# Writing out a quantised feed-forward network with a running maximum, and reordering TensorE and VectorE slots in a cross-attention

**Profile.** How to read it: one execution, slowest core, us unless ns; L and a number is a source line. 1 busy time by engine, 2 the same in 40 slices (tenths; PEclk the granted TensorE clock), 3 DMA queues, 4 the chain that set the end, 5 groups by cost and what they waited for, 6 DMA issues and landing times. The chain is left out here.

```text
span 3072.5 us, 74420 instructions
## 1 busy us (share of the span) xinstructions
PE 2578.0 (84%) x25425; PEld 2088.7 (68%) x25429; DVE 1726.8 (56%) x4329; ACT 1272.6 (41%) x3959; POOL 1022.8 (33%) x1320
## 2 busy tenths in 40 slices
PE   4998796376999999999764789989995996997796
PEld 3776785055677777777654667776884885776685
DVE  2555486654566666666566546664443894554434
ACT  2443343344444444444333345552452662443253
POOL 2000542035222232232324234444543452001654
PEclk8999897578999999999877989998997998997798
DMA  1000000003000000000200000011331000001333
GB/s 50 2 0 1 12 1 8 0 4 107 1 0 0 0 0 0 0 0 0 57 1 5 14 9 1 1 47 56 103 88 37 1 0 3 2 0 42 101 109 87
DMA packets 108175, 73.20 MB, mean 24 GB/s; under 512 B 19087, under 2 KB 101232, under 8 KB 107731
## 3 DMA queue, kind: packets, MB, share of 16 engines
q1 hardware_dynamic: 99795, 53.96, 6.2%
q0 software_dynamic: 8192, 16.79, 1.8%
HBM read 42.15 MB, written 28.57 MB: 23 GB/s over the span
## 5 line engine op out<-in xcount | busy, mean ns | idle before, releaser
L1520 POOL TENSOR_TENSOR l_xattn_probs<-l_xattn_probs,l_xattn_rsum 128x820 f32<-128x820 f32 x128 | 198.7, 1553 | 509.6 <-DVE l_xattn_rsum L1727 509.6
L1682 ACT ACTIVATE l_xattn_probs<-l_xattn_scores,l_xattn_neg_max 128x205 f32<-128x205 f32 x512 | 214.6, 431 | 169.5 <-DVE l_xattn_neg_max L1720 169.5
L1735 DVE COPY l_xattn_probs_t<-l_xattn_pt 103x512 f32<-103x512 f32 x256 | 175.4, 685 | 64.4 <-PE l_xattn_pt L1606 64.4
L2712 DVE TENSOR_TENSOR l_ffn_hidden<-l_ffn_silu,l_ffn_up 128x256 f32<-128x256 f32 x184 | 77.5, 421 | 184.4 <-ACT l_ffn_silu L2540 181.3
L1606 PE MATMUL l_xattn_pt<-ident,l_xattn_probs 128*103 128x128 f32 x1024 | 167.0, 286 | 4.5 <-DVE l_xattn_probs_t L1735 2.9
L1606 PEld LDWEIGHTS l_xattn_pt<-ident,l_xattn_probs 128*103 128x103 f32 x1024 | 127.0, 168 | 43.7 <-issue 43.4
L2540 ACT ACTIVATE l_ffn_silu<-l_ffn_gate 128x256 f32<-128x256 f32 x184 | 70.7, 384 | 195.5 <-PE l_ffn_up L2451 195.5
L2352 POOL DMA_INDIRECT mix_in<-l_ffn_tokens,l_ffn_row_of x128 | 123.2, 962 | 85.3 <-DVE l_ffn_row_of L2619 47.8
L1720 DVE TENSOR_REDUCE l_xattn_neg_max<-l_xattn_scores 128x4 f32<-128x820 f32 x128 | 129.3, 1010 | 38.7 <-PE l_xattn_scores L1592 38.4
L1623 PEld LDWEIGHTS l_xattn_o<-l_xattn_probs_t,l_xattn_v 103*64 103x64 f32 x2048 | 109.2, 136 | 60.3 <-issue 55.9
L1623 PE MATMUL l_xattn_o<-l_xattn_probs_t,l_xattn_v 103*64 103x128 f32 x2048 | 140.1, 279 | 0.7 <-DVE l_xattn_heads_out_t L1743 0.7
(11 more groups left out here) (746 smaller groups left out, 7185.1 us busy)
## 6 DMA issues: line engine op xcount, KB each, us to landing
mix_out<-l_ffn_sorted SPq DMA_DIRECT2D x20, 512.0 KB, 3.3
l_ffn_sorted<-mix_in SPq DMA_DIRECT2D x12, 512.0 KB, 5.5
mix_in<-zeros SPq DMA_DIRECT2D x10, 512.0 KB, 5.3
l_ffn_sorted<-mix_in SPq DMA_DIRECT2D x8, 448.0 KB, 6.8
mix_in<-l_ffn_tokens,l_ffn_row_of POOLq DMA_INDIRECT x128, 2.2
l_ffn_sorted<-mix_in SPq DMA_DIRECT2D x8, 256.0 KB, 2.9
mix_out<-l_ffn_sorted SPq DMA_DIRECT2D x8, 192.0 KB, 2.0
out<-x_tokens SPq DMA_DIRECT2D x2, 640.0 KB, 4.4
```

The lines of the kernel that those rows point to most:

```text
L1520: nc.gpsimd.tensor_tensor(P[:, u, :, 0:NK], P[:, u, :, 0:NK], rsum[:, u, :].unsqueeze(2).to_broadcast([128, 4, NK]), ALU.mult) \
L1682: last = nc.scalar.activation(P[:, u, hh, 0:NK], S_ps[:, u % 2, eo, jj * NK:(jj + 1) * NK], ACT.Exp, bias=nmax[:, u % 2, eo, jj:jj + 1], a ...
L1735: nc.vector.tensor_copy(PT[:, u % 2, pair, :], PT_ps[0:KH, :]).then_inc(turned_copied.sem, 1)
```

**Old kernel.**

| what | where | us |
|---|---|---|
| median of three runs | whole kernel | 3072.87 |
| the profiled execution's own time | whole kernel | 3074.3 |
| its span, granted clock 0.911 of full | whole kernel | 3072.5 |
| cross-attention of layer 1, 1000 to 1500 us: TensorE busy, clock 1.00 | of 500 | 492.74 |
| the same stretch: VectorE, ScalarE busy | of 500 | 312.08, 215.80 |
| copy of the turned probabilities, mean | L1735 | 0.685 |
| copy of the weighted values, one | L1743 | 0.42 |
| idle of the weight load queue before the scores', the turns' and the weighting's weights | 1024, 1024 and 2048 loads | 60.3, 43.7, 60.3 |
| layer 0 feed-forward, up part: three passes that quantise | L3704, L3708, L3712, 8 each | 3.8, 3.4, 3.4 |
| up part: SiLU on ScalarE, and table loads in that line | L3695, 24 and 4 | 16.1, 5.1 |
| down part: second pass, its idle before; scaling of the result, its idle before | L3808, L3815, 8 each | 7.7, 1.2; 6.0, 7.3 |

**Reference program.**

```
def quant(v, clip):                  # one scale for the whole tensor
    scale = sigmoid(clip) * max(abs(v)) / 127
    return clip_(round(v / scale), -128, 127) * scale
xq = quant(xn, clip_x)
h  = silu(xq @ wq_gate.T) * (xq @ wq_up.T)      # 352 hidden units
x  = x + quant(h, clip_down) @ wq_down.T        # needs max(abs(h)) over all tokens first
```

```
kv_in = concat(norm(ctx), norm(x))               # 77 + 128 tokens
q, k, v = norm(x) @ Wq, kv_in @ Wk, kv_in @ Wv
p = softmax(q @ k.T / 8)                         # per head, 128 x 205
x = x + concat_heads(p @ v) @ Wo
```

**Change tried.** In the feed-forward network the hardware loops are written out. ScalarE takes over the last quantising pass of the up part, and the third chunk of each tile goes over ScalarE (a scaled copy) and GpSimd (the product). Four pairs of PSUM banks replace two, and VectorE takes the absolute maximum of each tile inside the loop (`highest`), with one small maximum at the end, in place of one maximum over all hidden values. The down part has three input buffers and four PSUM banks. The PSUM banks of the weights are now given back before the up part begins.

In the cross-attention TensorE's slot becomes scores, weighting, turn, projection, turn, projections. VectorE's slot becomes reciprocals of the slot before, maxima, copy of the weighted values (now three slots behind, not four), and then the copies of turned probabilities and values.

The diff, cut to its core (most of the rest is indentation):

```diff
@@ -1630,19 +1630,17 @@
                 def slot(t, s, u):
                     mine = groups[u] if has(t, 1) else ()
                     two, three = earlier(t, s, u, 2), earlier(t, s, u, 3)
+                    if has(t, 0):
+                        scores(t, s, u)
+                    if live(three):
+                        weigh(*three)
                     if live(two):
                         turn(two[0], two[2], 0)
                     for i in mine[:1]:
                         project(t + 1, 1 - s, i)
-                    if has(t, 0):
-                        scores(t, s, u)
                     if live(two):
                         turn(two[0], two[2], 1)
-                    for i in mine[1:2]:
-                        project(t + 1, 1 - s, i)
-                    if live(three):
-                        weigh(*three)
-                    for i in mine[2:]:
+                    for i in mine[1:]:
                         project(t + 1, 1 - s, i)
                     if u == 3 and has(t, -1):
                         output(t - 1, 1 - s)
@@ -1753,17 +1751,17 @@
 
                 def slot(t, s, u):
                     mine = groups[u] if has(t, 1) else ()
-                    one, two, four = (earlier(t, s, u, lag) for lag in (1, 2, 4))
-                    if live(four):
-                        o_copy(*four)
+                    one, two, three = (earlier(t, s, u, lag) for lag in (1, 2, 3))
+                    if live(one):
+                        invert(one[0], one[2])
+                    if has(t, 0):
+                        maxima(t, u)
+                    if live(three):
+                        o_copy(*three)
                     if live(two):
                         copy_turned(two[0], two[2], 0)
-                    if live(one):
-                        invert(one[0], one[2])
                     for i in mine[:1]:
                         v_copy(t + 1, 1 - s, i)
-                    if has(t, 0):
-                        maxima(t, u)
                     if live(two):
                         copy_turned(two[0], two[2], 1)
...
                     for i in mine[1:]:
 ...
+        with Scope(nc, "l0_weights") as ws:
+            w_ps = [ws.ps(f"w_t{i}", [128, 512]) for i in range(3)]
 ...
+        highest = sc.sb("highest", [128, N])
         with Scope(nc, "l0_up") as up:
             qa = up.sb("rounded", [128, 2, 512])
             xq = up.sb("x_whole", [128, 2, 512], BF16)
-            sg = up.sb("silu", [128, 2, 512])
-            gu = [[up.ps(f"{n}{i}", [128, 512]) for n in ("gate", "up")] for i in range(2)]
-            rounded, clipped_, whole = (up.counter(n) for n in ("rounded", "clipped", "whole"))
-            filled, silu_done, h_done = (up.counter(n, 3) for n in ("filled", "silu_done", "h_done"))
-
-            def pairs(eng, body):
-                with eng.Fori(0, N // 2) as it:
-                    for s in range(2):
-                        body(it * 2 + s, s)
+            sg = up.sb("silu", [128, 4, 512])
+            su = up.sb("up_scaled", [128, 2, 512])
+            gu = [[up.ps(f"{n}{i}", [128, 512]) for n in ("gate", "up")] for i in range(4)]
+            rounded, clipped_, whole, filled, silu_done, h_done, up_copied, third_done, raised = (
+                up.semaphore(n) for n in ("rounded", "clipped", "whole", "filled", "silu_done", "h_done", "up_copied",
+                                          "third_done", "highest_made"))
             up.begin()
 ...
                 @block.scalar
                 def _(act):
+                    def make_whole(t):
+                        act.wait_ge(clipped_, t + 1)
+                        if t >= 2:
+                            act.wait_ge(filled, 3 * t - 3)
+                        nc.scalar.activation(xq[:, t % 2, :], qa[:, t % 2, :], ACT.Copy, bias=-MAGIC).then_inc(whole, 1)
+
+                    make_whole(0)
+                    make_whole(1)
+                    for k in range(3 * N):
+                        t, i = divmod(k, 3)
+                        act.wait_ge(filled, k + 1)
+                        if k >= 4:
+                            before_t, before_i = divmod(k - 4, 3)
+                            if before_i < 2:
+                                act.wait_ge(h_done, 2 * before_t + before_i + 1)
                             else:
+                                act.wait_ge(third_done, before_t + 1)
+                        nc.scalar.activation(sg[:, k % 4, :], gu[k % 4][0][:, :], ACT.Silu, scale=both[:, i:i + 1]) \
+                            .then_inc(silu_done, 1)
+                        if i == 2:
+                            if t >= 2:
+                                act.wait_ge(third_done, t - 1)
+                            nc.scalar.activation(su[:, t % 2, :], gu[k % 4][1][:, :], ACT.Copy, scale=both[:, 5:6]) \
+                                .then_inc(up_copied, 1)
+                            if t + 2 < N:
+                                make_whole(t + 2)
 
                 @block.vector
                 def _(dve):
-                    def quantize(t, s):
-                        filled.wait_steps(dve, t if isinstance(t, int) and t < 1 else t - 1)
-                        settle(dve, up.passed)
 ...
-                        clipped_.wait(dve, t, 1)
-                        settle(dve, up.passed)
-                        nc.vector.tensor_scalar(xq[:, s, :], qa[:, s, :], MAGIC, None, ALU.subtract) \
-                            .then_inc(whole.sem, 1)
 ...
-        with nc.Block() as block:
-            @block.gpsimd
-            def _(pool):
-                pool.wait_ge(scaled, 3)
-                nc.gpsimd.partition_all_reduce(amax[:, 1:2], mx[:, 0:1], 128, REDUCE_MAX) \
-                    .then_inc(all_max, 1)
-
-            @block.vector
-            def _(dve):
 ...
-                nc.vector.tensor_reduce(mx[:, 1:4], hid[:, :, :], AX.X, ALU.max, apply_absolute_value=True) \
-                    .then_inc(scaled, 1)
-                dve.wait_ge(scaled, 2)
-                nc.vector.tensor_reduce(mx[:, 0:1], mx[:, 1:4], AX.X, ALU.max).then_inc(scaled, 1)
 ...
+                    def quantize(t):
+                        if t >= 2:
+                            dve.wait_ge(whole, t - 1)
+                        nc.vector.tensor_scalar(qa[:, t % 2, :], c["nT"][:, t * 512:(t + 1) * 512], inv_scale[:, 0:1], QMAX,
+                                                ALU.mult, ALU.min).then_inc(rounded, 1)
+                        dve.wait_ge(rounded, t + 1)
+                        nc.vector.tensor_scalar(qa[:, t % 2, :], qa[:, t % 2, :], -QMAX - 1, MAGIC, ALU.max, ALU.add) \
+                            .then_inc(clipped_, 1)
+
+                    quantize(0)
+                    quantize(1)
+                    def product(t, i):
+                        k = 3 * t + i
+                        dve.wait_ge(silu_done, k + 1)
+                        nc.vector.scalar_tensor_tensor(out=hid[:, i, t * 512:(t + 1) * 512], in0=gu[k % 4][1][:, :],
+                                                       scalar=both[:, 3 + i:4 + i], in1=sg[:, k % 4, :],
+                                                       op0=ALU.mult, op1=ALU.mult).then_inc(h_done, 1)
+
+                    def raise_highest(t):
+                        dve.wait_ge(h_done, 2 * t + 2)
+                        dve.wait_ge(third_done, t + 1)
+                        nc.vector.tensor_reduce(highest[:, t:t + 1], hid[:, :, t * 512:(t + 1) * 512], AX.XY, ALU.max,
+                                                apply_absolute_value=True).then_inc(raised, 1)
+
+                    for t in range(N):
+                        product(t, 0)
+                        if t + 2 < N:
+                            quantize(t + 2)
+                        product(t, 1)
+                        if t:
+                            raise_highest(t - 1)
+                    raise_highest(N - 1)
+                    dve.wait_ge(raised, N)
+                    nc.vector.tensor_reduce(mx[:, 0:1], highest[:, :], AX.X, ALU.max).then_inc(scaled, 1)
+                    dve.wait_ge(all_max, 2)
 ...
+                @block.gpsimd
+                def _(pool):
+                    for t in range(N):
+                        pool.wait_ge(silu_done, 3 * t + 3)
+                        pool.wait_ge(up_copied, t + 1)
+                        nc.gpsimd.tensor_tensor(hid[:, 2, t * 512:(t + 1) * 512], sg[:, (3 * t + 2) % 4, :], su[:, t % 2, :],
+                                                ALU.mult).then_inc(third_done, 1)
+                    pool.wait_ge(scaled, 2)
+                    nc.gpsimd.partition_all_reduce(amax[:, 1:2], mx[:, 0:1], 128, REDUCE_MAX).then_inc(all_max, 1)
 
         with Scope(nc, "l0_down") as dn:
-            qa = dn.sb("rounded", [128, 2, 3, 512])
-            hq = dn.sb("h_whole", [128, 2, 3, 512], BF16)
+            qa = dn.sb("rounded", [128, 3, 3, 512])
+            hq = dn.sb("h_whole", [128, 3, 3, 512], BF16)
```

(133 more changed lines are left out.)

136 lines of the change are left out of this document (23 added, 113 removed).

**Effect.** Slower: a run takes 1.7% more time than it did.

The changed kernel takes 3127.57 us (3126.6 to 3131.38, 4 runs) against 3073.49 us before; the ratio is 1.0174, with a 95% interval of 1.0156 to 1.0192. It is 54 us, 1.7%, slower.

What follows compares the result with a forecast made beforehand. The prediction took the cross-attention as bound by TensorE (22.2 us a tile, busy 98%) and the feed-forward up part by short buffers. 3073 - 37 (feed-forward) + 46 (cross-attention) = 3082 us, range 3035 to 3108.

Steps and rivals of the forecast that it cites:

- the term for the stalls: Layer 1 cross-attention: TensorE waits for the copy of turned probabilities, 1.0 to 1.3 us in two slots of four, 2.3 a tile.
- The feed-forward term: Feed-forward stage: up part with maximum from about 70 us to about 40, down part loses about 8 idle; 37 us gained.
- The links of the chain as listed: Cross-attention: from the projection's end through exponentials and reciprocals to the copy of turned probabilities, 5.1 us against 3.9 to 4.1 other work.
- The saved change of tile shape: Cross-attention, TensorE: score and weighting blocks side by side save one change per slot, 0.2 us each, 0.8 us a tile.
- the net of 1.5 us a tile: Cross-attention: stalls of 2.3 us a tile net of the 0.8 saved, for some 31 tiles: 46 us lost.
- The way to the other side: Cross-attention: chain fits in TensorE's slot, no stalls appear, saved shape changes give 25 us; the time ends at 3011 us.

**Why the prediction was wrong.**

The forecast was a small loss, 3082 us in a range of 3035 to 3108. It was 3127.57. The direction held, and so did the two mechanisms named for the cross-attention: reciprocals that hold up VectorE's list, and one change of tile shape fewer in each slot. What failed is the term for the stalls. It left out a second wait, the round trip through the PSUM bank that the two turns (transposes of the probabilities) of a slot share.

**The main cause.** With the new slot orders the cross-attention of layer 1 makes TensorE wait between the two turns. With the feed-forward change alone the kernel took 3044.5 us, with the reordered slots too 3127.6: 83 us. Two parts of it were separated. First, VectorE puts the reciprocals at the head of the slot; they wait for exponentials that ScalarE holds behind the copy of the second projection. With VectorE's old order 49 us came back (3078.6 us), with ScalarE's copies moved behind its exponentials 51 us (3076.6). Second, the round trip of turn, copy and turn takes 1.70 us, and with the scores moved out only the turn and one projection fill it, 1.2 to 1.4 us. A second projection put there, in the kernel with VectorE's old order, gave back another 39.5 us (3039.2).

**Where a tile's time goes.** Count each block of matmuls from its first start to the first start of the next block, in 25 tiles from the middle of the stage. A wait is what a block takes above the same block in a kernel where nothing waits there. The projection behind a turn that has waited starts 0.49 us after it and not 0.44; this is the fourth column.

| kernel, us a tile | tile | waits for copies of turned probabilities: before the second turn of slots 0 to 3, if not said otherwise | behind late turns | rest |
|---|---|---|---|---|
| before, and feed-forward change alone | 22.43 | 0 | 0 | 22.43 |
| changed | 25.15 | 0.31, 1.44, 1.20, 0.32 | 0.22 | 21.67 |
| VectorE's old order | 23.45 | 0.31, 0.48, 0.32, 0.32; 0.13 in the weighting | 0.22 | 21.67 |
| ScalarE's copies behind its exponentials | 23.32 | 0.31, 0.48, 0.32, 0.32 | 0.22 | 21.67 |
| VectorE's old order, two projections between the turns | 22.17 | 0.50 in the weighting | 0 | 21.67 |
| scores and weighting both between the turns | 22.30 | 0.58 before the first turn of slot 3 | 0.05 | 21.67 |

In the kernel before no wait could be told apart in this stretch. The changed kernel's tile is 2.72 us longer: 3.49 us of waits less 0.77 us saved.

**The feed-forward term, forecast 37 us gained.** The range given for it was 30 to 43; its two parts, 30 and 8, add to 38. In its stage it was 35.0: 26.0 in the up part with the maximum (forecast 30), 8.2 in the down part (forecast 8), 0.8 ahead of them. The product loop was bound by VectorE as forecast, 3.8 us a tile (26.7 us from the first to the last of eight partial maxima) against 4.1. Four table loads of 1.28 us became one, since the loop had one in each iteration. The Trainium skill ("ScalarE: Activation LUTs", section "What ACT_TABLE_LOAD costs") gives 1283 ns a load, and the traces agree to the digit. In the whole kernel the gain is 29.3 us; 4.6 of the missing 5.7 lie in layer 3's attention, where TensorE's full clock was granted later in the work (that attention spans 155.0 us in place of 150.4).

**The stalls, forecast 1.0 to 1.3 us in two slots of four, 2.3 us a tile.** This is the step that failed: they cost 3.49 us a tile. The two long stalls came where they were forecast. The links of the chain as listed add to 4.98 us, not 5.1; the trace has 5.17 us against 3.93 us of other work, an idle time of 1.24 us in one slot and of 1.00 in the next. By the starts of the matmuls they cost a little more, 1.44 and 1.20 us. But the other two slots were taken as free, and they are not: there the turns lie 1.7 us apart too, of which 0.31 and 0.32 us are loss, though the profile prints only 0.16 to 0.18 us as idle. The forecast had compared printed durations: a turn and a query projection are printed with 0.68 and 1.06 us, more than the 1.70 of the round trip, but by their starts they take 0.52 and 0.89. The last 0.22 us come behind the late turns, whose weights load only after the wait.

**The saved change of tile shape, forecast 0.8 us a tile gained.** This term held, at 0.77 us a tile, 24 us in the stage, and the waits hid it: without them all five kernels in which the weighting follows the scores come to the same 21.67 us. So the net of 1.5 us a tile (46 us) became 2.72 (84 us of the 85.3 that the stage lost), and the whole of the difference is in the stalls. (The 22.2 us taken for a tile before are 22.43 by the starts.) The shape change is real in the trace of the kernel before:

```profile
1102.81 0.68 PE L1606 MATMUL l_xattn_pt<-ident,l_xattn_probs 128*103 128x128 f32 x4
...
1103.22 0.28 PEld L1566 LDWEIGHTS l_xattn_proj<-l_xattn_wkv,l_xattn_tile 128*103 128x103 f32 x2
1103.33 1.02 PE L1566 MATMUL l_xattn_proj<-l_xattn_wkv,l_xattn_tile 128*103 128x512 f32 x2
...
1104.28 0.65 PEld L1592 LDWEIGHTS l_xattn_scores<-l_xattn_k_t,l_xattn_q_t 64*128 64x128 f32 x8 [0.78 <-issue]
1104.28 0.97 PE L1592 MATMUL l_xattn_scores<-l_xattn_k_t,l_xattn_q_t 64*128 64x205 f32 x8
```

The projection's load begins 0.27 us before the printed end of the turn. The scores have another tile shape (64 rows), and their load begins with their first matmul, 0.95 us after the projection's; where another projection follows, this one takes 0.86. The block behind a change loses nearly as much again: this turn, which follows the weighting, is 0.52 us ahead of its projection, and a turn with no change before it 0.44. By the Trainium skill ("TensorE: Matmul & The Clock Gate", section "Step-by-step: what each phase is for") loads are pulled ahead of running matmuls when the row groups do not conflict or the load goes to the background buffer, and this trace agrees for the turns and projections; at a change of tile shape no load ran ahead.

**The way to the other side** (chain fits, stalls fail to appear, 3011 us) did not come. With two projections between the turns, where 0.50 us of waits a tile are left, the kernel took 3039.2 us, and with scores and weighting both between the turns, where 0.64 are left, 3036.5. With none left, 29.3 us from the feed-forward network and 24 from the slots would make some 3020 us, an estimate from these measurements; no run shows it.

**What to carry to other kernels.**

Where a PSUM bank is handed back and forth between two engines, write down the round trip (here 1.7 us: work, signal, copy, signal) and check that between the two uses there is that much other work, in every slot; moving a block out from between them costs the difference even if every engine has idle time. An instruction that waits for a slow engine should not stand at the head of an in-order list, because all that stands behind it waits too: reciprocals of 0.17 us cost some 50 us here. Read a matmul block's cost from its first matmul to the first of the next block, not from its printed duration, and expect a short wait to cost more than its printed idle, as the weights behind it are no longer loaded ahead. A total can hide a gain: the saved shape changes were worth 24 us in a kernel that lost 54.

**What the runs showed of the hardware that I had not expected.**

VectorE's second quantising pass, which took 0.43 us in each of its eight executions before, takes 0.90 us in the mean after (up to 1.37), where GpSimd multiplies at the same time in the case shown. The timeline of the kernel after:

```profile
541.01 1.37 POOL L3764 TENSOR_TENSOR l_ffn_hidden<-l_up_silu,l_up_up_scaled 128x512 f32<-128x512 f32 x1 [1.99 <-ACT l_up_up_scaled L3707]
541.30 1.37 DVE L3720 TENSOR_SCALAR l_up_rounded<-l_up_rounded 128x512 f32<-128x512 f32 x1
```

VectorE's pass ends 0.29 us after GpSimd's product, at 542.67 and 542.38. That costs 3.8 us over the eight passes. The Trainium skill ("SBUF — State Buffer", section "SBUF: two separate sides") calls the port pair of the two engines an exclusive lock for a whole instruction in VectorE's two-port modes, and the trace looks like it; no run isolated it.

The reduction over the partitions on GpSimd started 0.10 us after the maximum it needs before (597.61 to 597.71), and 3.4 us after it in the changed kernel, where it follows GpSimd's products in the same block:

```profile
566.96 0.16 DVE L3747 TENSOR_REDUCE l_ffn_abs_max<-l_ffn_highest 128x1 f32<-128x8 f32 x1
570.47 0.38 POOL L3767 PARTITION_ALL_REDUCE l_ffn_abs_max_all<-l_ffn_abs_max  x1 [5.84 <-issue]
```

What fills those 3.4 us the trace does not show; they are nearly as much as the 4 us by which the up part gained less than forecast, but no run took them out.

The grant of the full clock at the start of layer 3's attention came at different points of the same work: with the same instructions, that attention spanned 150.4 us before and 155.0 with the feed-forward change alone. A change in one stage thus went along with 4 to 5 us in a much later one: with VectorE's old order that attention spanned 150.5 us again, and with both slot orders changed 154.9. What decides it no run shows.
